# Attention in 16 heads on Trainium2: the probabilities of both query tiles of 14 heads turned by DMA, a subtraction moved to GpSimd and a reciprocal to VectorE

## The chip, the cores and the metric

The kernel runs on the 8 cores of one Trainium2 chip, each with its own part of the work and without any exchange. The metric is the device time of the slowest core in microseconds; smaller is better. TensorE (PE) multiplies and transposes, VectorE (DVE), ScalarE (ACT) and GpSimd (POOL) work elementwise, SyncE (SP) issues transfers to the core's 16 DMA engines.

## The reference

```python
x = x + attn_a(_layernorm(x), ...)   # linear attention, 16 heads
x = x + ffn(_layernorm(x), ...)
x = x + attn_b(_layernorm(x), ...)   # latent attention, 16 heads, below
x = x + ffn(_layernorm(x), ...)      # x: (2, 1024, 256)
...
scores = jnp.einsum('bhqd,bhkd->bhqk', q, k) * attn_scale
causal = jnp.tril(jnp.ones((s, s), dtype=bool))
scores = jnp.where(causal[None, None], scores, -jnp.inf)
probs = jax.nn.softmax(scores, axis=-1)
out = jnp.einsum('bhqk,bhkd->bhqd', probs, v)
out = out.transpose(0, 2, 1, 3).reshape(b, s, h * d_v)
return out @ w_proj
```

The change touches `attn_b` alone: for each of 16 heads the scores of the queries against 1024 keys, a causal softmax, and the product with the values.

## The kernel before

Four cores share a batch. Each has 256 query tokens as its own, in two tiles of 128: tile 0 sees 512 keys, tile 1 all 1024. The products that need more than one pass are written as sums of a high and a low part (`_hi`, `_lo`), the low one being the rest after rounding. The keys and values are latent (64 wide), so that a head's score needs its own query (`query(h)`), and its output is a sum over keys of probability times latent value (`values(h, i)`).

One head h goes through the engines so:

- TensorE: `scores(h, 1)` (6 matmuls of 128x512), `values(h - 3, ...)` (36 small matmuls), `turn_probs(h - 1, 0)` (4 transposes), `scores(h, 0)` (3 matmuls), `query(h + 2)` (5 matmuls).
- VectorE: `whole_half` and `masked_half` (the minimum, with the mask), `probs_rows_lo` (the rest of tile 1's probabilities after rounding to f16, 128x1024), `keep_output` (the output of head h - 3 times the inverse of the row sum), and `probs_lo` (the same rest for tile 0, after its transposition).
- ScalarE: `exps(h, i)` (the exponential, in PSUM for tile 1 and into SBUF for tile 0, with the row sum), `probs_hi` (tile 0's transposed probabilities rounded to f16), `copy_query`, `probs_rows_hi` (tile 1's probabilities rounded to f16, 128x1024).
- GpSimd: `head_in` and `split_query` (splits of weights and query), `invert_sums` (row sums to the power -1).
- SP: two DMA transposes a head, of `rows_hi` into `p_hi` and of `rows_lo` into `p_lo`, 128x1024 in f16 each, both of tile 1. Head 15 (`LAST`) has none: TensorE transposes it all.

So tile 1 is turned by DMA and tile 0 by TensorE. The `rows` buffers are two deep, `p_hi` and `p_lo` three (`PT`); the transposes of head h wait until the values of head h - 3 are done, and `values(h, 1)` waits for both transposes of head h. The order on each engine is the order of the calls in the code; semaphores with names such as `rows_hi_done` and `hi_turned` order the engines against each other. After head 15 the outputs are transposed and projected, and the last FFN follows.

In the profile `wide` is one large SBUF buffer, in which `o`, `rows_hi`, `rows_lo` and `probs` lie; `pair` and `one` are PSUM banks; `b_kq` are keys and queries.

Of the kernel before, what the change touches and what calls it, by code (L numbers as in the profile page):

```python
# [1133 lines left out]
def latent_attention_and_ffn(L):  # L1134
    nc = L.nc
    with ExitStack() as ctx:
# [26 lines left out]
        probs = L.w_proj.rearrange("p h n -> p (h n)")[:, 0:2 * BLOCKS * P].rearrange("p (h n) -> p h n", h=2)  # L1163
# [4 lines left out]
        rows_hi, rows_lo = (L.o[:, n:n + S].bitcast(F16).rearrange("p (h k) -> p h k", h=2)  # L1168
                            for n in (NOWN * H * RKV, NOWN * H * RKV + S))
# [18 lines left out]
        rows_hi_done, rows_lo_done = sem("rows_hi_done"), sem("rows_lo_done")  # L1188
# [19 lines left out]
        s_b = [[L.banks[4].unsqueeze(1)] * 2, [L.pair[0][:, :, :], L.pair[1][:, :, :]]]  # L1208
        q_b = L.banks[5]
        pt_b = [L.banks[0], L.banks[1], L.banks[6]]  # L1210
        o_b = L.banks[7]
# [6 lines left out]
        minus_one, minus_one_set = sb("minus_one", [P, NOWN]), sem("minus_one_set")  # L1218

        LAST = H - 1  # L1220
        on_pe = lambda h: (GROUPS - 1,) if h < LAST else (0, 1, GROUPS - 1)
        counted = lambda h, g: h + 1 + (on_pe(h).index(g) if h == LAST else 0)
        turns = lambda h: 16 * (h // 2 + 1)

# [23 lines left out]
        @block.gpsimd  # L1248
        def _(pool):
# [35 lines left out]
            def invert_sums(h):  # L1285
                for e in exp_done:
                    pool.wait_ge(e, h + 1)
                if h >= PT:
                    pool.wait_ge(o_kept, h - PT + 1)
# [3 lines left out]
            nc.gpsimd.memset(minus_one[:, :], -1.0).then_inc(minus_one_set, 1)  # L1293
            pool.wait_ge(minus_one_set, 1)
# [11 lines left out]
            for h in range(EARLY, H):  # L1306
# [11 lines left out]
        def _(dve):  # L1318
# [57 lines left out]
            def probs_lo(h, g):  # L1376
                blocks = slice(g * PER, (g + 1) * PER)
                dve.wait_ge(p_hi_done, counted(h, g))
                nc.vector.tensor_tensor(p_lo[:, h % PT, blocks, :], pt_b[g].rearrange("p (k n) -> p k n", n=P),  # L1379
                                        p_hi[:, h % PT, blocks, :], ALU.subtract).then_inc(p_lo_done, 1)  # L1380

            def probs_rows_lo(h):

                dve.wait_ge(rows_hi_done, h + 1)
                if h >= 2:
                    dve.wait_ge(lo_turned[h % 2], turns(h - 2))
                nc.vector.tensor_tensor(rows_lo[:, h % 2, :], s_b[1][h % 2].rearrange("p a n -> p (a n)"),  # L1387
                                        rows_hi[:, h % 2, :], ALU.subtract
                                        ).then_inc(rows_lo_done, 1)
# [31 lines left out]
            whole_half(0)  # L1421
            latents_lo(TPB - 2)
            latents_lo(TPB - 1)
            masked_half(0, 0)
# [4 lines left out]
            for h in range(1, H):  # L1429
                whole_half(h)  # L1430
                masked_half(h, 1)
                probs_rows_lo(h - 1)
                if h >= 3:
                    keep_output(h - 3)
                masked_half(h, 0)
                probs_lo(h - 1, GROUPS - 1)
            keep_output(H - 3)
            for g in on_pe(LAST):
                probs_lo(LAST, g)
            for n in range(NOWN):  # L1440
                keep_output(H - NOWN + n)
# [18 lines left out]
        def _(act):  # L1460
# [53 lines left out]
            def exps(h, i):  # L1514
# [5 lines left out]
                if h >= 2 and i == 0:  # L1520
                    act.wait_ge(pt_done, h - 1)
                src = s_b[i][h % 2]
                at = slice(first_block[i] * P, (first_block[i] + len(groups_of[i]) * PER) * P)
                dst = src if i == 1 and h < LAST else probs[:, h % 2, at].rearrange("p (a w) -> p a w", w=BANK)
# [4 lines left out]
            def probs_hi(h, g):  # L1529
                blocks = slice(g * PER, (g + 1) * PER)  # L1530
                act.wait_ge(pt_done, counted(h, g))
                if h >= PT:
                    act.wait_ge(pv_done, NOWN * (h - PT + 1))
                nc.scalar.activation(p_hi[:, h % PT, blocks, :], pt_b[g].rearrange("p (k n) -> p k n", n=P), ACT.Copy
                                     ).then_inc(p_hi_done, 1)

            def probs_rows_hi(h):

                act.wait_ge(exp_done[1], h + 1)
# [4 lines left out]
                nc.scalar.activation(rows_hi[:, h % 2, :], s_b[1][h % 2].rearrange("p a n -> p (a n)"), ACT.Copy).then_inc(rows_hi_done, 1)  # L1544
# [22 lines left out]
            for h in range(H):  # L1567
                for i in (0, 1) if h == 0 else (1, 0):
                    if h >= 1 and i == 0:
                        probs_hi(h - 1, GROUPS - 1)  # L1570
                        if h + 2 < H:
                            copy_query(h + 2)
                    exps(h, i)
                if h == 0:
                    absorbed.keep_outputs_hi(act, absorbed.NG - 1)
                if h < LAST:
                    probs_rows_hi(h)
                if h == 0:
                    copy_query(2)
            for g in on_pe(LAST):  # L1580
# [11 lines left out]
        def _(pe):  # L1592
# [53 lines left out]
            def scores(h, i, halves=range(NOWN)):  # L1646
# [5 lines left out]
                if h >= 1 and i == 0:  # L1652
                    pe.wait_ge(exp_done[0], h)
                elif h >= 2:
# [184 lines left out]
```

## Time and profile before

| | |
|---|---|
| median of 3 runs | 227.72 us (227.27 to 228.36) |
| the profiled execution, its own time | 227.97 us |
| span of its slowest core (core 6) | 226.2 us |
| spans of the 8 cores | 225.0 to 226.2 us |
| busy: PE, DVE, ACT, POOL | 93%, 69%, 57%, 41% |
| granted TensorE clock, mean of the cores | 0.985 to 1.000 |

Each time is in microseconds from the start of the span. The attention of the changed part runs from about 127 to 205 us. A busy engine is not for that reason the one that sets the pace; the chain of waits is followed back from the last instruction, at each step to what released it.

### The profile page before, as it was taken

How to read it: one execution, taken by the hardware profiler on the slowest of the kernel's cores; microseconds unless marked ns; L12 is line 12 of the kernel's file. 1: busy time of each engine (PE TensorE's matmuls, PEld its weight loads, DVE VectorE, ACT ScalarE, POOL GpSimd, SP SyncE). 2: the span in 40 equal slices, each digit the busy share in tenths (PEclk: the TensorE clock that was granted, in tenths of full speed). 3: DMA queues.
4: the chain of work that ended last, by engine and by line, in shares of the span. 5: the costliest groups of instructions: out<-in, count | busy, mean ns of one | idle time of the engine just before them, and what ended most of it. 6: DMA issues, size and time to landing. Idle time of an engine off the chain costs nothing.

```text
span 226.2 us, 4888 instructions; the slowest of 8 cores (225.0 to 226.2 us)
## 1 busy us (share of the span) xinstructions
PE 210.1 (93%) x1787; PEld 180.8 (80%) x1787; DVE 156.7 (69%) x393; ACT 128.6 (57%) x270; POOL 91.9 (41%) x157
## 2 busy tenths in 40 slices
PE   6769999888999999999999988999999999799994
PEld 6559988686888988887788666888888987699893
DVE  3655321896578365667879679999999999674453
ACT  2532766635534333344375379899899898643351
POOL 4417399443020000900465636775766745102000
PEclk9997999999999999999999999999999999999998
DMA  6979695001993000000000014959969799500001
GB/s 140 271 205 198 122 212 122 2 4 32 313 269 131 0 0 3 0 1 0 4 0 0 3 44 100 135 120 148 91 149 143 83 145 141 116 4 0 3 0 46
DMA packets 54776, 19.80 MB, mean 88 GB/s; under 512 B 44384, under 2 KB 54752, under 8 KB 54752
## 3 DMA queue, kind: packets, MB, share of 16 engines
q1 hardware_dynamic: 54752, 19.49, 44.6%
q8 instruction: 14, 0.23, 0.5%
q14 instruction: 10, 0.08, 0.1%
HBM read 11.36 MB, written 0.26 MB: 51 GB/s over the span
## 4 chain that ended last, share of the span: by engine, by line
DVE 24%; PE 18%; issue 5%; DMA 2%; POOL 1%; ACT 1%; DVEq 0%; POOLq 0%
DVE wide L1387 7%; DVE pair L1371 5%; DVE b_half_min L1362 4%; PE pair L1096 3%; DVE b_p_lo L1379 3%; PE pair L1754 2%; DMA b_p_lo<-wide 2%; PE pair L1611 2%; PE one L759 2%; PE one L1105 2%; PE one L1694 1%; PE pair L772 1%; DVE b_neg_max L1371 1%; DVE wide L1394 1%; PE pair L1600 1%
## 5 line engine op out<-in xcount | busy, mean ns | idle before, releaser
L1660 PE MATMUL pair<-b_kq 128*128 128x512 f32 x144 | 40.3, 405 | 2.2 <-DVE wide L1387 1.8
L1660 PEld LDWEIGHTS pair<-b_kq 128*128 128x128 f32 x144 | 24.7, 189 | 6.7 <-POOL b_kq L1282 1.5
L165 POOL TENSOR_TENSOR ln_var_eps<-ln_mv,eps 128x1 f32<-128x1 f32 (+3 forms) x13 | 2.6, 199 | 57.3 <-DVE ln_mv L158 57.2
L1694 PEld LDWEIGHTS one<-b_v,b_p_hi 128*128 128x128 f16 x384 | 17.4, 98 | 5.3 <-issue 5.3
L1694 PE MATMUL one<-b_v,b_p_hi 128*128 128x64 f16 x384 | 19.1, 193 | 1.4 <-DMA b_p_lo<-wide 1.4
L1525 ACT ACTIVATE pair<-pair,b_neg_max 128x1024 f32<-128x1024 f32 x15 | 16.3, 1088 | 5.8 <-DVE b_neg_max L1371 5.8
L1694 PE MATMUL one<-b_v,b_p_lo 128*128 128x64 f16 x192 | 18.5, 193 | 0.0
L1387 DVE TENSOR_TENSOR wide<-pair,wide 128x1024 f16<-128x1024 f32 x15 | 18.3, 1220 | 0.0
L967 PE MATMUL pair<-f_xt_hi,gu_hi 128*128 128x512 f32 x44 | 17.6, 400 | 0.3 <-ACT f_xt_hi L923 0.3
L930 ACT ACTIVATE f_gate<-pair,gate_s 128x512 f32<-128x512 f32 (+1 forms) x12 | 8.3, 689 | 16.8 <-PE pair L967 16.8
L967 PE MATMUL pair<-f_xt_hi,gu_lo 128*128 128x512 f32 x44 | 17.4, 396 | 0.0
L1694 PEld LDWEIGHTS one<-b_v,b_p_lo 128*128 128x128 f16 x192 | 17.0, 98 | 0.0
L873 DVE SCALAR_TENSOR_TENSOR f_hid<-pair,up_s,f_gate 128x512 f32<-128x512 f32 (+1 forms) x12 | 9.0, 748 | 9.5 <-ACT f_gate L930 9.5
L1544 ACT ACTIVATE wide<-pair 128x1024 f16<-128x1024 f32 x15 | 15.4, 1024 | 0.0
L933 ACT ACTIVATE f_h_hi<-f_hid 128x512 fp32r<-128x512 f32 (+1 forms) x12 | 7.6, 631 | 12.8 <-DVE f_hid L873 12.8
L1371 DVE CUSTOM_DVE_ANT_0 pair<-pair,mask,b_half_min 128x512 f32<-128x512 f32 x16 | 12.1, 759 | 2.7 <-PE pair L1660 0.5
L982 PE MATMUL one<-dn_hi,f_h_hi 128*128 128x256 f32 x48 | 13.5, 287 | 0.1
L967 PE MATMUL pair<-f_xt_lo,gu_hi 128*128 128x512 f32 x44 | 13.5, 395 | 0.0
L1290 POOL TENSOR_TENSOR b_r_sum<-b_row_sum,b_minus_one 128x2 f32<-128x2 f32 x16 | 11.1, 697 | 5.6 <-ACT wide L1525 5.6
L1280 POOL CAST b_kq<-b_q_raw 128x256 fp32r<-128x256 f32 x14 | 5.6, 399 | 19.1 <-ACT b_q_raw L1511 19.1
L982 PE MATMUL one<-dn_lo,f_h_hi 128*128 128x256 f32 x48 | 13.2, 281 | 0.0
L1525 ACT ACTIVATE wide<-pair,b_neg_max 128x512 f32<-128x512 f32 (+1 forms) x17 | 12.1, 711 | 1.0 <-DVE b_neg_max L1371 1.0
(221 smaller groups left out, 625.7 us busy)
## 6 DMA issues: line engine op xcount, KB each, us to landing
wide<-in_w_proj SPq DMA_DIRECT2D x1, 2048.0 KB, 13.7
wide<-in_w_dq_nope_t SPq DMA_DIRECT2D x1, 1536.0 KB, 8.1
x_res<-in_x SPq DMA_DIRECT2D x3, 256.0 KB, 6.6
wide<-in_gate_t SPq DMA_DIRECT2D x2, 320.0 KB, 6.3
wide<-in_up_t SPq DMA_DIRECT2D x2, 320.0 KB, 4.3
wide<-in_down_t SPq DMA_DIRECT2D x1, 640.0 KB, 6.1
w_dk<-in_w_dk_nope_t SPq DMA_DIRECT2D x1, 512.0 KB, 9.6
w_dv<-in_w_dv_t SPq DMA_DIRECT2D x1, 512.0 KB, 11.3
```

Of the source, the lines that this page charges most:

```text
L873: nc.vector.scalar_tensor_tensor(out=hid[rows, t % 2, :], in0=up[rows, :], scalar=L.up_s[rows, t:t + 1], in1=gate[rows, t % 2, :], op0=ALU ...
L930: nc.scalar.activation(gate[to, t % 2, :], g_b[t % 2][rows, :], ACT.Silu, scale=L.gate_s[rows, t:t + 1]).then_inc(gated, 1)
L967: mm = nc.tensor.matmul(dst, wt[:, kk, w], xt[:, kk, chunk(c)], start=(part == 0 and kk == 0 and n == 0), stop=(part == 1 and kk == KD - 1))
L982: mm = nc.tensor.matmul(y_of(i), h[:, t, i * P:(i + 1) * P], w[:, t, :], start=(t == 0 and n == 0 and i % 2 == 0), stop=(t == FT and n == ...
L1290: nc.gpsimd.tensor_tensor(r_sum[:, h % PT, :], row_sum[:, h % PT, :], minus_one[:, :], ALU.pow).then_inc(r_sum_done, 1)
L1362: nc.vector.tensor_reduce(half_min[:, h % 2:h % 2 + 1], s_b[1][h % 2][:, 0, :], AX_X, ALU.min).then_inc(half_min_done, 1)
L1371: nc.vector.tensor_tensor_reduce(out=s, in0=s, in1=L.mask[:, :, :].rearrange("p r n -> p (r n)"), scale=1.0, scalar=half_min[:, h % 2:h % ...
L1387: nc.vector.tensor_tensor(rows_lo[:, h % 2, :], s_b[1][h % 2].rearrange("p a n -> p (a n)"), rows_hi[:, h % 2, :], ALU.subtract).then_inc( ...
L1525: nc.scalar.activation(dst, src, ACT.Exp, scale=-1.0, bias=neg_max[:, h % 2, i:i + 1], accum_out=row_sum[:, h % PT, i:i + 1]).then_inc(exp ...
L1544: nc.scalar.activation(rows_hi[:, h % 2, :], s_b[1][h % 2].rearrange("p a n -> p (a n)"), ACT.Copy).then_inc(rows_hi_done, 1)
L1660: mm = nc.tensor.matmul(s_b[i][h % 2][:, a, :], q[:, h % 2, own], keys[:, a * CH:(a + 1) * CH], start=(n == 0), stop=(n == len(terms) - 1))
L1694: mm = nc.tensor.matmul(dst, pr[:, h % PT, first_block[i] + k, :], v16[:, k, v:v + RKV], start=(k == 0 and n == 0), stop=(k == last and n ...
```

## The change

For heads 0 to 13 (h below `BY_PE` = 14) the probabilities of both tiles are turned by DMA, in transposes of 12 blocks (128x1536) instead of 8. Tile 0's exponential still goes to SBUF; ScalarE rounds it there to the high rows, GpSimd subtracts for the low rows (two heads later in its program), and `invert_sums` is done by VectorE with a reciprocal. Head 14 keeps the old way (tile 1 by DMA, tile 0 by TensorE), head 15 is all TensorE's. `probs` lies in another part of the same buffer, `rows_hi` and `rows_lo` are longer, and tile 0's scores have two PSUM banks in turn instead of one. TensorE's `values` of head h - 3 stand behind `query(h + 2)`; at the end the turns of head 15's tile 1 stand ahead of the values of head 13.

```diff
-        s_b = [[L.banks[4].unsqueeze(1)] * 2, [L.pair[0][:, :, :], L.pair[1][:, :, :]]]
+        s_b = [[L.banks[4].unsqueeze(1), L.banks[6].unsqueeze(1)], [L.pair[0][:, :, :], L.pair[1][:, :, :]]]
...
@@ SP
             for h in range(LAST):
-                at = slice(0, TPB)
                 if h >= PT:
                     sp.wait_ge(pv_done, NOWN * (h - PT + 1))
...
-                    sp.wait_ge(rows_done, h + 1)
-                    sp.dma_start_transpose(turned[:, h % PT, at, :], rows[:, h % 2, :]).then_inc(signal[h % 2], 16)
+                    sp.wait_ge(rows_done[1], h + 1)
+                    if h < BY_PE:
+                        sp.wait_ge(rows_done[0], h + 1)
+                    n = BLOCKS if h < BY_PE else TPB
+                    sp.dma_start_transpose(turned[:, h % PT, 0:n, :], rows[:, h % 2, 0:n * P]).then_inc(signal[h % 2], 16)
@@ GpSimd
-                nc.gpsimd.tensor_tensor(r_sum[:, h % PT, :], row_sum[:, h % PT, :], minus_one[:, :], ALU.pow
-                                        ).then_inc(r_sum_done, 1)
+            def probs_rows_lo(h):
+
+                pool.wait_ge(rows_hi_done[0], h + 1)
+                if h >= 2:
+                    pool.wait_ge(lo_turned[h % 2], turns(h - 2))
+                nc.gpsimd.tensor_tensor(rows_lo[:, h % 2, columns(0)], probs[:, h % 2, columns(0)],
+                                        rows_hi[:, h % 2, columns(0)], ALU.subtract).then_inc(rows_lo_done[0], 1)
...
                 split_query(h)
-                if h >= 3:
-                    invert_sums(h - 3)
-            for h in range(H - 3, H):
-                invert_sums(h)
+                probs_rows_lo(h - EARLY)
@@ VectorE
+            def invert_sums(h):
+                for e in exp_done:
+                    dve.wait_ge(e, h + 1)
+                if h >= PT:
+                    dve.wait_ge(o_kept, h - PT + 1)
+                nc.vector.reciprocal(r_sum[:, h % PT, :], row_sum[:, h % PT, :]).then_inc(r_sum_done, 1)
...
@@ ScalarE
+                src = s_b[1][h % 2].rearrange("p a n -> p (a n)") if i == 1 else probs[:, h % 2, columns(0)]
+                nc.scalar.activation(rows_hi[:, h % 2, columns(i)], src, ACT.Copy).then_inc(rows_hi_done[i], 1)
@@ TensorE
             for h in range(H):
                 if h >= 1:
                     scores(h, 1)
-                    if h >= 3:
-                        values(h - 3, 1)
-                        values(h - 3, 0)
-                    turn_probs(h - 1, 0)
+                    if h > BY_PE:
+                        turn_probs(h - 1, 0)
                     scores(h, 0)
                 if h + 2 < H:
                     query(h + 2)
+                if h >= 3:
+                    values(h - 3, 1)
+                    values(h - 3, 0)
+            turn_probs(LAST, 1)
             values(H - 3, 1)
             values(H - 3, 0)
-            turn_probs(LAST, 1)
             turn_probs(LAST, 0)
```

SP's queue at the end of the heads, the last five transposes; the shape is that of the destination, in blocks of 128 columns. Before:

```order
L1245 DMA_TRANSPOSE b_p_lo<-wide 128x8x128 [waits b_rows_lo_done]
L1245 DMA_TRANSPOSE b_p_hi<-wide 128x8x128 [waits b_rows_hi_done,b_pv_done]
L1245 DMA_TRANSPOSE b_p_lo<-wide 128x8x128 [waits b_rows_lo_done]
L1245 DMA_TRANSPOSE b_p_hi<-wide 128x8x128 [waits b_rows_hi_done,b_pv_done]
L1245 DMA_TRANSPOSE b_p_lo<-wide 128x8x128 [waits b_rows_lo_done]
```

The same place now:

```order
L1252 DMA_TRANSPOSE b_p_lo<-wide 128x12x128 [waits b_rows_lo0_done,b_rows_lo1_done]
L1252 DMA_TRANSPOSE b_p_hi<-wide 128x12x128 [waits b_rows_hi0_done,b_rows_hi1_done,b_pv_done]
L1252 DMA_TRANSPOSE b_p_lo<-wide 128x12x128 [waits b_rows_lo0_done,b_rows_lo1_done]
L1252 DMA_TRANSPOSE b_p_hi<-wide 128x8x128 [waits b_rows_hi1_done,b_pv_done]
L1252 DMA_TRANSPOSE b_p_lo<-wide 128x8x128 [waits b_rows_lo1_done]
```

All but the last pair have grown from 8 blocks to 12, and the low one waits for VectorE's and for GpSimd's part of the rows.

ScalarE's queue for one head in the middle of the attention (`b_q_raw` is the copied query, `pair` a bank of scores, `wide` the SBUF rows). Before:

```order
L1525 ACTIVATE pair,b_row_sum<-pair,b_neg_max 128x1024 [waits b_r_sum_done,b_max1_done]
L1534 ACTIVATE b_p_hi<-one 128x512 [waits b_pv_done,b_pt_done]
L1511 ACTIVATE b_q_raw<-pair,row_scale 128x256 [waits b_q_lo_done,b_q_done]
L1525 ACTIVATE wide,b_row_sum<-pair,b_neg_max 128x512 [waits b_pt_done,b_r_sum_done,b_max0_done]
L1544 ACTIVATE wide<-pair 128x1024 [waits b_hi1_turned,b_exp1_done]
```

Now:

```order
L1543 ACTIVATE pair,b_row_sum<-pair,b_neg_max 128x1024 [waits b_r_sum_done,b_max1_done]
L1529 ACTIVATE b_q_raw<-pair,row_scale 128x256 [waits b_q_lo_done,b_q_done]
L1562 ACTIVATE wide<-pair 128x1024 [waits b_hi0_turned,b_exp1_done]
L1543 ACTIVATE wide,b_row_sum<-pair,b_neg_max 128x512 [waits b_rows_lo0_done,b_r_sum_done,b_max0_done]
L1562 ACTIVATE wide<-wide 128x512 [waits b_hi0_turned,b_exp0_done]
```

The copy of tile 0's transposed probabilities (L1534) is gone, the 1024 high rows have moved ahead of tile 0's exponential, and a copy of 512 columns from SBUF stands right behind it.

## Rows read from the trace of the kernel before

**Rows 1.** The page, parts 1 and 2: totals, and 40 slices of the span.

```profile
PE 210.1 (93%) x1787; PEld 180.8 (80%) x1787; DVE 156.7 (69%) x393; ACT 128.6 (57%) x270; POOL 91.9 (41%) x157
...
DMA  6979695001993000000000014959969799500001
```

**Rows 2.** Busy time in one head's stretch; then clock, DMA share, GB/s.

```profile
core 6: us, PE busy (x) PEld busy (x) DVE busy (x) ACT busy (x) POOL busy (x), PEclk, DMA share, GB/s
...
164.80:169.00 4.20, 4.20 (x56) 3.64 (x55) 4.06 (x9) 3.76 (x8) 2.87 (x6) 1.00 0.63 141
```

**Rows 3.** The chain of waits in one head: start, us, what.

```profile
149.61 0.68 DVE b_half_min L1362
...
151.24 1.08 DVE wide L1387
152.32 0.20 DVE wide L1394
...
153.26 0.55 DVE b_p_lo L1379
153.80 0.68 DVE b_half_min L1362
```

**Rows 4.** Timeline of ScalarE in one head: start, us, line, what.

```profile
148.19 0.59 ACT L1534 ACTIVATE b_p_hi<-one 128x512 f16<-128x512 f32 x1
148.89 0.48 ACT L1511 ACTIVATE b_q_raw<-pair,row_scale 128x256 f32<-128x256 f32 x1
149.26 0.69 ACT L1525 ACTIVATE wide<-pair,b_neg_max 128x512 f32<-128x512 f32 x1
149.84 0.20 ACT L1525 ACTIVATION_READ_ACCUMULATOR wide<-pair,b_neg_max 128x1 f32 x1
149.93 1.02 ACT L1544 ACTIVATE wide<-pair 128x1024 f16<-128x1024 f32 x1
```

**Rows 5.** Timeline of SP's queue, core 6: start, us of the issue.

```profile
133.58 1.34 SPq L1245 DMA_TRANSPOSE b_p_hi<-wide  x1
...
138.69 1.23 SPq L1245 DMA_TRANSPOSE b_p_hi<-wide  x1
...
144.12 1.97 SPq L1245 DMA_TRANSPOSE b_p_lo<-wide  x1
...
192.80 1.80 SPq L1245 DMA_TRANSPOSE b_p_hi<-wide  x1
194.64 1.31 SPq L1245 DMA_TRANSPOSE b_p_lo<-wide  x1
```

**Rows 6.** Transfers of 169 to 170 us, and of 141.6 to 191.6.

```profile
DMA packets 1038, 0.26 MB, mean 259 GB/s; under 512 B 1038, under 2 KB 1038, under 8 KB 1038
```

```profile
DMA packets 25319, 6.42 MB, mean 128 GB/s; under 512 B 25309, under 2 KB 25309, under 8 KB 25309
```

**Rows 7.** Issue to landing in us: issues of 159.41, 142.70 and 190.09.

```profile
b_p_hi<-wide SPq DMA_TRANSPOSE x1, 2.8
```

```profile
b_p_hi<-wide SPq DMA_TRANSPOSE x1, 4.2
```

```profile
b_p_lo<-wide SPq DMA_TRANSPOSE x1, 5.3
```

**Rows 8.** Timeline of SP's queue on core 3.

```profile
151.88 2.88 SPq L1245 DMA_TRANSPOSE b_p_lo<-wide  x1
154.86 2.03 SPq L1245 DMA_TRANSPOSE b_p_hi<-wide  x1
```

**Rows 9.** The chain of waits behind the last heads.

```profile
190.09 5.28 DMA b_p_lo<-wide
...
197.62 0.44 PE one L1675 x4
198.05 1.05 PE one L1694 x36
```

**Rows 10.** Groups of instructions by form, GpSimd: count, busy us, mean ns.

```profile
L1290 POOL TENSOR_TENSOR b_r_sum<-b_row_sum,b_minus_one 128x2 f32<-128x2 f32 x16 | 11.1, 697 | 5.6 <-ACT wide L1525 5.6
...
L301 POOL TENSOR_TENSOR w_lo<-w_raw,w_hi 128x512 fp32r<-128x512 f32 x3 | 4.1, 1376 | 3.1 <-ACT w_hi L462 3.1
```

More of the change, by code:

```diff
@@ L1187, in latent_attention_and_ffn @@
         pt_done, p_hi_done, p_lo_done = sem("pt_done"), sem("p_hi_done"), sem("p_lo_done")
-        rows_hi_done, rows_lo_done = sem("rows_hi_done"), sem("rows_lo_done")
+        rows_hi_done, rows_lo_done = ([sem(f"rows_{n}{i}_done") for i in range(NOWN)] for n in ("hi", "lo"))
         hi_turned, lo_turned = ([sem(f"{n}{i}_turned") for i in range(2)] for n in ("hi", "lo"))
@@ L1430, in _ @@
                 whole_half(h)
+                if h >= 3:
+                    invert_sums(h - 3)
                 masked_half(h, 1)
                 probs_rows_lo(h - 1)
+                masked_half(h, 0)
                 if h >= 3:
                     keep_output(h - 3)
[L1435 to L1438, printed above, removed]
+                if h - 1 == BY_PE:
+                    probs_lo(h - 1, GROUPS - 1)
+            invert_sums(H - 3)
+            for g in range(GROUPS):
                 probs_lo(LAST, g)
+                if g == 0:
+                    keep_output(H - 3)
             for n in range(NOWN):
+                if n == 0:
+                    invert_sums(H - NOWN)
+                    invert_sums(LAST)
                 keep_output(H - NOWN + n)
@@ L1520, in exps @@
                 if h >= 2 and i == 0:
-                    act.wait_ge(pt_done, h - 1)
+                    act.wait_ge(rows_lo_done[0], h - 1)
                 src = s_b[i][h % 2]
-                at = slice(first_block[i] * P, (first_block[i] + len(groups_of[i]) * PER) * P)
-                dst = src if i == 1 and h < LAST else probs[:, h % 2, at].rearrange("p (a w) -> p a w", w=BANK)
+                in_place = i == 1 and h < LAST
+                dst = src if in_place else probs[:, h % 2, columns(i)].rearrange("p (a w) -> p a w", w=BANK)
                 nc.scalar.activation(dst, src, ACT.Exp,
@@ L1531, in probs_hi, with probs_rows_hi @@
                 act.wait_ge(pt_done, counted(h, g))
-                if h >= PT:
-                    act.wait_ge(pv_done, NOWN * (h - PT + 1))
-                nc.scalar.activation(p_hi[:, h % PT, blocks, :], pt_b[g].rearrange("p (k n) -> p k n", n=P), ACT.Copy
+                act.wait_ge(pv_done, NOWN * (h - PT + 1))
+                nc.scalar.activation(p_hi[:, h % PT, blocks, :], turned_to(h, g).rearrange("p (k n) -> p k n", n=P), ACT.Copy
                                      ).then_inc(p_hi_done, 1)
-            def probs_rows_hi(h):
-                act.wait_ge(exp_done[1], h + 1)
+            def probs_rows_hi(h, i):
+                act.wait_ge(exp_done[i], h + 1)
                 if h == 0:
@@ L1568, in _ @@
                 for i in (0, 1) if h == 0 else (1, 0):
-                    if h >= 1 and i == 0:
+                    if i == 0 and h > BY_PE:
                         probs_hi(h - 1, GROUPS - 1)
+                    exps(h, i)
+                    if h >= 1 and i == 1 and h < LAST:
                         if h + 2 < H:
                             copy_query(h + 2)
-                    exps(h, i)
+                        probs_rows_hi(h, 1)
                 if h == 0:
                     absorbed.keep_outputs_hi(act, absorbed.NG - 1)
-                if h < LAST:
-                    probs_rows_hi(h)
+                    probs_rows_hi(h, 1)
+                if h < BY_PE:
+                    probs_rows_hi(h, 0)
                 if h == 0:
                     copy_query(2)
-            for g in on_pe(LAST):
+            for g in range(GROUPS):
                 probs_hi(LAST, g)
@@ L1651, in scores @@
                     pe.wait_ge(q_lo_done, h - EARLY + 1)
[L1652 to L1655 removed]
+                if h >= 2:
+                    pe.wait_ge(*((exp_done[0], h - 1) if i == 0 else (rows_lo_done[1], h - 1)))
                 own = slice(i * P, (i + 1) * P)
@@ L1689, in values @@
                 for k in range(last + 1):
-                    if k % PER == 0 and (i == 0 or h == LAST):
+                    if k % PER == 0 and (h == LAST or i == 0 and h >= BY_PE):
                         pe.wait_ge(p_lo_done, counted(h, groups_of[i][k // PER]))
```

52 lines of the change are left out of this document (24 added, 28 removed).

## The prediction

> **What bounds the kernel now.** I read the page first: TensorE is busy for 93% of the span, and the share of the 16 DMA engines is high in just the slices in which the attention of the last block runs, 24 to 34 [rows 1]. Then the busy time of one head in that stretch: in 4.20 us TensorE 4.20, VectorE 4.06, ScalarE 3.76, GpSimd 2.87 [rows 2]. TensorE's ends are modelled, so that a full TensorE does not say that it is the bound. The chain of waits says which it is: from head to head it runs through VectorE alone, half minimum, masked minimum, the low rows at 1.08, the kept output, the other masked minimum, and p_lo at 0.55, and comes round after 153.80 - 149.61 = 4.19 us [rows 3]. So VectorE sets the pace and TensorE has its work fitted in beside it. ScalarE's timeline shows what it does in a head: p_hi, the query copy, the exponential of tile 0 with its accumulator read, the high rows (1.02 us for 1024 columns) [rows 4].
>
> The fourth party is SP's queue with its two transposes of a head. Alone, a transpose of 128x1024 holds SP for 1.23 us, in close succession 1.31, with 0.04 us between 192.80 + 1.80 and 194.64 [rows 5]. Two a head are 2.6 of 4.19 us, so SP has slack now. The data moves at 1038 packets in a microsecond; 25319 packets in a stretch with 24 transposes are about 1055 a transpose, 1.0 us each [rows 6]. A transpose lands 2.8 us after its issue when nothing disturbs it. But nine of the 30 landed late, the first after 4.2 us, the last after 5.3 [rows 7]: one every (190.09 - 142.70) / 8 = 5.9 us, where the stream halts for some 2 us. Where such a halt meets an issue, SP is held too: 1.97 and 1.80 us for an issue of 1.26 on this core [rows 5], 2.88 and 2.03 one behind the other on core 3 [rows 8]. One of these halts is already on the chain: 5.28 us from the issue of the low part of head 13 to its use [rows 9].
>
> **The change, part by part.** *VectorE* loses p_lo of heads 0 to 13, 0.55 us on the chain, and gains a reciprocal of 128x2, which no row has; above it is bounded by the smallest operation of the neighbourhood, the kept output of 128x128 with 0.20 on the chain [rows 3], below by nothing. It stands between the half minimum and the masked one, where VectorE waits for the signal of the first anyway, so I take half of it, 0.1: VectorE could turn a head in 4.19 - 0.55 + 0.10, about 3.75.
>
> *ScalarE* loses p_hi, 0.59 us, and gains the high rows of tile 0, 128x512 from SBUF. Nearest rows: 0.59 for the 512 columns of p_hi, half of 1.02 below [rows 4]. It stands right behind the exponential it reads, so it waits for the accumulator read of 0.20 and its signal, which today's high rows, two instructions away from their exponential, do not: plus 0.1 to 0.2. ScalarE then needs 3.76 + 0.15, about 3.9 us a head.
>
> *GpSimd* loses the power of 0.70 us and gains a subtraction of 128x512 in SBUF; the nearest row is the 128x512 one with 1.38 us [rows 10]. 2.87 - 0.70 + 1.38 = 3.55, under ScalarE's. *TensorE* loses four transposes, 0.44 us [rows 9], and waits for others, so this is worth nothing by itself. By these four a head would take 3.9 instead of 4.19.
>
> *SP and the DMA* get half as much again: 28 transposes of 1536 columns in place of 1024, two stay as they are. An issue of 1536 columns has no row. From below it costs the same 1.23, if the time is fixed; from above 1.5 x 1.31 = 1.97. I take it as proportional, 1.5 x 1.26 + 0.04 = 1.93 us from one issue to the next, because on the row 192.80 a halt of the data lengthens the issue, so the issue hands out its work piece by piece and does not post one command. The data itself would take 1.5 x 1.0 us, less than the issue. Two a head are 3.86 us: SP alone is as full as ScalarE, before any halt. In "DMA: Bandwidth & Descriptors" of the Trainium skill, section on why a DMA increments its semaphore by 16, the older generations are said to push one command per tile of an SBUF-to-SBUF transpose, which would speak for the proportional price too.
>
> What is full cannot take in the halts. Nine late landings come from about eight halts. Each held SP by 0.54, 0.71, 0.81 and 1.66 us where it was issuing (the four issues of [rows 5] and [rows 8] less their undisturbed 1.26 and 1.22): 0.93 in the mean. SP will now always be issuing, so I charge 1.0 us for each of eight. Not all reaches TensorE at once: values(h) comes three heads after its scores, behind the transposes by about 2 us. Two halts use that up; from then on values waits and everything behind it (the scores of the next head, its exponential, its rows) comes later, but the buffers are deep enough (three of p_hi, two of rows) that SP never has to wait for rows again. So the end is worked out along SP's queue alone.
>
> **The sum.** Before, head 0's high part is issued at 133.58 and the last low part ends at 194.64 + 1.31 = 195.95 [rows 5]. After, heads 0 and 1 are still paced by ScalarE: the high part of head 0 is 0.6 us later for the added copy, that of head 1 at about 139.3 (138.69 before [rows 5], plus 0.6). Then 26 large issues x 1.93 = 50.2, two small 2.6, eight halts 8.0: 200.1. The landing follows 1.6 us behind the end of an issue (2.9 less 1.31), 201.7. TensorE's values of head 14 began at 198.05 before [rows 9] and now begin at 201.7: 3.65 us later. Behind them (output transposes, projection, the last FFN) nothing is changed. The profiled execution took 227.97 us (span 226.2 and 1.8 around it), 0.25 over the median 227.72: 227.97 + 3.65 = 231.6 there, **231.4 us** against the median.
>
> The new order at the end (turns of head 15 ahead of values(13), values behind the query) would have hidden part of the 5.28 us wait; I cost it at nothing, since the low part of head 14 then lands last and all of that work is done before it. If DMA isn't late, it is worth the wait that is left, below 1 us. The moved buffers and the second PSUM bank for tile 0's scores are cover that the pace never reaches: nothing.
>
> **The rivals.** *A. The transposes keep up* (0.18). Then ScalarE's 3.9 us a head is the pace: 13 x 0.29 = 3.8 us saved, 227.97 - 3.8 is 224.2, **224.0** on the median. It needs an issue of 1536 columns under about 1.6 us, or halts that don't hold SP. Against it: SP's 3.86 a head by proportion, and the four long issues. "Advanced Engine Details and Errata" of the Trainium skill, section X-Bar Transpose (TRN2), has transposes as fast as ordinary DMAs, 350 to 400 GB/s; by that a large one would take about 1.1 us of data and this rival would be the likely one. The row says 1038 packets of 256 B in a microsecond, some 265 GB/s, and SP's issue is slower still.
>
> *B. Break-even* (0.14). Issues at 1.5 x 1.23 and halts at 0.5: 26 x 1.885 + 2.6 + 4.0 from 139.3 end at 194.9, landed 196.5; with the order at the end, 226.5 to 228.5, **227.3**. It decides at halts of about 0.6 us each.
>
> *C. GpSimd's subtraction is late as well* (0.10). The low transpose needs it; if it falls behind the two query splits of the next head (0.7 us each way), every low issue starts up to 0.7 us later: 13 x 0.3 to 0.7 on top, **236**. Against it: GpSimd's 3.55 us of a head of 4.4, and the 1.93 us that SP spends on the high part first.
>
> The forecast itself, slower by the transposes, has 0.58. Its own bounds: blocks of 0.54 and issues of 1.885 give 226.6; issues of 1.97 + 0.04 and halts of 1.3 give 235.9; its own range is 227.5 to 235.5. The whole range, 225.0 to 235.5, leaves out most of A and of C. This kernel's runs tell 0.5% from no change, 1.1 us. Faster holds A and a part of B (0.22), the same most of B and the forecast's lowest end (0.13), slower the rest of the forecast, and C (0.65).
>
> **What the profile after would show.** Right: issues of b_p_hi and b_p_lo with 1.8 to 2.0 us each and SP without gaps; the share of the DMA engines over 1 in most heads; landings of 4 us and more as the rule; TensorE's values line released by DMA, and chain time on DMA instead of VectorE; 4.3 to 4.7 us a head from head 4 on; VectorE and ScalarE below 90% busy there. The first three heads faster than before, about 3.9. Wrong: issues near 1.3 us, no DMA wait before the last head, ScalarE without idle time (A); SP waiting for GpSimd (C). What would upset the sum most is the halts: their number goes with something that this profile doesn't name, and a kernel in which DMA never rests may meet more of them, or fewer.

## The result, and the profile after

The changed kernel takes 226.61 us (median of 20 runs, 224.44 to 230.36), the kernel before 227.38 us on the same chip (20 runs, 226.68 to 228.43): ratio 0.9956, 95% interval 0.9937 to 0.9976. That is 0.8 us less by the medians, not the 3.65 us more that was forecast. The ratio, and the counts of runs below, leave out slow executions (3 of the changed kernel's 20, in which three or four cores had mean clocks of 0.960 to 0.977), while the medians have them in. The profiled execution took 225.66 us, its slowest core 223.9.

The page's parts 1, 2 and 4 of the changed kernel, against [rows 1]:

```profile
PE 208.0 (93%) x1731; PEld 180.7 (81%) x1731; DVE 149.0 (67%) x395; ACT 129.4 (58%) x270; POOL 96.9 (43%) x154
...
PEclk9999999999999999999999996999999999998887
DMA  5997891003991000000000037999999999200001
...
PE 42%; DMA 5%; DVE 3%; issue 1%; ACT 1%; SPq 1%; DVEq 0%
```

The DMA engines are busy in every slice of the heads, as forecast, and yet the chain holds only 5% of DMA. The granted clock is below full in the last four slices, and in one at 134 us (told of at e10). The chain of waits inside the heads, core 1, answers to [rows 3]:

```profile
152.06 0.59 PE pair L1664 x5
152.65 1.07 PE one L1713 x36
153.71 1.51 PE pair L1679 x6
155.22 0.69 PE one L1679 x3
155.91 0.59 PE pair L1664 x5
```

`query`, `values`, `scores(h, 1)`, `scores(h, 0)`, and round again after 155.91 - 152.06 = 3.85 us, all of it TensorE's. On core 6 it was 4.19 us by VectorE. But the prediction had read one core alone. On core 0 of the kernel before, the chain of the same heads runs through TensorE alone:

```profile
152.71 1.07 PE one L1694 x36
153.77 0.47 PE one L1675 x4
...
156.90 1.07 PE one L1694 x36
```

It comes round after 156.90 - 152.71 = 4.19 us, with `turn_probs` (L1675, 0.47 us) in it. So TensorE and VectorE were equally full before, and the change took work from both: TensorE's head fell from 4.19 to 3.85 us with the four transposes gone (the scores take 2.20 us together instead of 2.07, hence not the whole 0.47). The busy time of 4 us there, against [rows 2]:

```profile
150.00:154.00 4.00, 4.00 (x52) 3.52 (x52) 3.62 (x11) 3.97 (x9) 3.61 (x7) 1.00 1.28 217
```

VectorE has fallen to 3.62 of 4.00; ScalarE is as full as TensorE, as the forecast's 3.9 us a head had it; GpSimd has 3.61. No transpose is on the chain there. The group of GpSimd's new subtraction, then the issues of both transposes by tile on core 1 (ns: least, median, most; first and last start), against [rows 5] and [rows 7]:

```profile
L1297 POOL TENSOR_TENSOR wide<-wide 128x512 f16<-128x512 f32 x14 | 16.3, 1162 | 6.2 <-ACT wide L1562 4.0
```

```profile
L1252 SPq DMA_TRANSPOSE b_p_hi<-wide x15: 1277/1413/2367, 131.7 to 187.7; - x15
```

```profile
L1252 SPq DMA_TRANSPOSE b_p_lo<-wide x15: 1269/1569/3497, 134.4 to 189.1; - x15
...
  PE one L1713: 3.1, 2
...
DMA to landing us min/median/max: 3.3/4.8/5.5
```

An issue of 12 blocks holds SP for 1.27 us at least and 1.41 or 1.57 in the median, not for 1.93. The landings of 4 us and more are there as forecast, but TensorE waited for the low parts only twice, 3.1 us together: 0.9 in a head at 183 us, and 2.2 at the end. Now the end of the attention. The chain on core 1, the slowest, against [rows 9]:

```profile
189.06 4.76 DMA b_p_lo<-wide
...
195.16 1.56 PE pair L1784 x14
...
207.14 6.69 PE pair L1096 x48
```

On core 3, at full clock:

```profile
187.75 4.37 DMA b_p_lo<-wide
...
193.47 1.56 PE pair L1784 x14
...
205.53 5.96 PE pair L1096 x48
```

And before, on its core 6:

```profile
199.10 1.56 PE pair L1764 x14
...
211.04 5.73 PE pair L1096 x48
```

The output transposes of the last tile (x14) start at 193.47 on core 3 and at 195.16 on core 1, against 199.10 before: 5.6 and 3.9 us earlier. Core 3 keeps it: its span is 220.7 instead of 226.2. Core 1, which is 1.7 us behind core 3 here already, doesn't: the same 48 matmuls of the last FFN take 6.69 us instead of 5.73, and its span is only 2.3 us shorter. The windows say why (third number from the end: the granted clock), changed kernel first, then before:

```profile
203.60:221.00 17.40, 16.69 (x123) 15.94 (x121) 8.45 (x22) 6.11 (x14) 0.90 (x3) 0.81 0.00 1
```

```profile
207.60:222.80 15.20, 14.59 (x123) 13.76 (x120) 7.80 (x20) 5.87 (x14) 0.84 (x3) 1.00 0.01 1
```

```profile
core 1: 223.9 us, clock 0.974
...
core 3: 220.7 us, clock 1.000
```

What TensorE did ahead of that is in the windows of core 1, and of core 6 before:

```profile
192.00:194.00 2.00, 0.05 (x2) 0.08 (x3) 1.24 (x4) 0.39 (x1) 0.00 (x0) 1.00 0.04 4
```

```profile
194.00:196.00 2.00, 0.57 (x19) 0.53 (x19) 1.59 (x5) 1.61 (x5) 0.07 (x1) 1.00 0.90 201
```

It stood still for (2.00 - 0.05) us, and 0.25 more in the window ahead, while the last low part was under way: 2.2 us. On the eight cores this wait is 1.5 to 2.3 us long, against 1.1 to 1.8 before (core 6: 1.4). It is longest on cores 0 and 1, the two that fall later, but not by much: core 6 waits for nearly as long and stays at 1.00. The wait of TensorE on core 6, and core 6's last FFN:

```profile
PE one L1713 <- DMA b_p_lo<-wide: 2.1, 1, 2.1
```

```profile
203.60:221.00 17.40, 14.22 (x114) 13.22 (x112) 7.82 (x20) 6.06 (x14) 0.82 (x2) 1.00 0.05 16
```

Over all runs the lower clock and the longer span go together. Before, the median core has a span of 224.5 us and the slowest 225.7, and in 62 runs (those that the experiments below are compared with, on three chips) no core's mean clock was under 0.98. After, in 17 runs, cores at 0.98 or more take 221.9 us in the median, cores below it 224.4; there were 32 such cores of 136, in 13 of the 17 runs, and they came mostly in neighbouring pairs such as 0 and 1. Of these 32 mean clocks 27 are 0.966 to 0.968 or 0.975; the profile's two cores, with the stretch at 0.81, have 0.974 and 0.975. So a core at full clock gains 2.6 us, and the slowest core, which is the metric, about 1.2 (224.5 against 225.7), or 0.8 by the 20 runs.

### The profile page after: what moved, and what is told of

Read it like the earlier page. It is cut to its first block, busy times and chain, and to the rows that moved or that the text cites. A ratio compares the mean times of both kernels' runs of the same rounds, so it can differ in the third digit from the quotient of the medians.

```text
span 223.9 us, 4776 instructions; the slowest of 8 cores (220.3 to 223.9 us)
## 1 busy us (share of the span) xinstructions
PE 208.0 (93%) x1731; PEld 180.7 (81%) x1731; DVE 149.0 (67%) x395; ACT 129.4 (58%) x270; POOL 96.9 (43%) x154
## 4 chain that ended last, share of the span: by engine, by line
PE 42%; DMA 5%; DVE 3%; issue 1%; ACT 1%; SPq 1%; DVEq 0%
PE pair L1679 12%; PE one L1713 7%; DMA b_p_lo<-wide 5%; PE pair L1096 4%; PE pair L1664 3%; PE pair L1774 2%; PE pair L1632 2%; PE one L1105 2%; PE one L759 2%; PE one L1679 2%; PE pair L772 1%; PE one L59 1%; PE pair L1621 1%; PE pair L1644 1%; PE pair L1784 1%
## 5 line engine op out<-in xcount | busy, mean ns | idle before, releaser
L1679 PE MATMUL pair<-b_kq 128*128 128x512 f32 x120 | 33.3, 417 | 0.9 <-DVE wide L1391 0.8
L1679 PEld LDWEIGHTS pair<-b_kq 128*128 128x128 f32 x120 | 21.9, 194 | 5.6 <-POOL b_kq L1289 1.0
L1297 POOL TENSOR_TENSOR wide<-wide 128x512 f16<-128x512 f32 x14 | 16.3, 1162 | 6.2 <-ACT wide L1562 4.0
L1364 DVE TENSOR_REDUCE b_half_min<-pair 128x1 f32<-128x512 f32 x16 | 11.1, 691 | 4.8 <-PE pair L1679 4.8
L880 DVE TENSOR_TENSOR f_h_lo<-f_hid,f_h_hi 128x512 fp32r<-128x512 f32 x10 | 8.2, 818 | 6.3 <-ACT f_h_hi L933 6.3
```

The source lines that it names most:

```text
L1297: nc.gpsimd.tensor_tensor(rows_lo[:, h % 2, columns(0)], probs[:, h % 2, columns(0)], rows_hi[:, h % 2, columns(0)], ALU.subtract).then_in ...
L1364: nc.vector.tensor_reduce(half_min[:, h % 2:h % 2 + 1], s_b[1][h % 2][:, 0, :], AX_X, ALU.min).then_inc(half_min_done, 1)
L1679: mm = nc.tensor.matmul(s_b[i][h % 2][:, a, :], q[:, h % 2, own], keys[:, a * CH:(a + 1) * CH], start=(n == 0), stop=(n == len(terms) - 1))
```

## The experiments

Two questions. Why are the transposes not the bound (issue price, halts)? And where does the rest of the gain go? My theory for the second: TensorE stands still while the last transposes land, and the lower clock follows from that. The rivals: the denser heads cause it, or any shift of the schedule does. The clocks below show two kinds of fall, and they have to be kept apart: a stretch at 0.50 (1.2 GHz) close behind a wait, and the long one at 0.81 in the last FFN. Every ratio is to the kernel before on the same chip. Two experiments are compared by their ratios, one per cent being 2.3 us.

### The price of an issue

**e8** issues each transpose of the kernel before as two of 4 blocks, the same data in twice the commands.

```diff
-        turns = lambda h: 16 * (h // 2 + 1)
+        turns = lambda h: 32 * (h // 2 + 1)
...
-                    sp.dma_start_transpose(turned[:, h % PT, at, :], rows[:, h % 2, :]).then_inc(signal[h % 2], 16)
+                    for b in range(0, TPB, HALF):
+                        sp.dma_start_transpose(turned[:, h % PT, b:b + HALF, :], rows[:, h % 2, b * P:(b + HALF) * P]
+                                               ).then_inc(signal[h % 2], 16)
```

> The kernel before with each DMA transpose of 8 blocks issued as two of 4 blocks. It prices the issue by its size. Theory 1 (an issue has a large fixed part: 8 blocks 1.23 us, 12 blocks 1.27 at the least): an issue of 4 blocks takes 1.1 to 1.2 us, SP is busy 4 x 1.2 = 4.8 us a head, and the heads slow from 4.19 to 4.8: 8 us slower. Rival (proportional, as I had it): 0.62 us each, the time as before.

Measured: 250.38 us, ratio 1.1014 (1.0983 to 1.1046). The line of the transposes, core 3 (the landing is that of both), and three of its pairs of issues in the heads:

```profile
L1246 SPq DMA_TRANSPOSE b_p_lo<-wide x30: 1221/1237/2442, 135.5 to 218.5; - x30
...
  PE one L1696: 17.5, 11
...
DMA to landing us min/median/max: 2.3/2.4/4.7
```

```profile
149.81 2.46 SPq L1246 DMA_TRANSPOSE b_p_hi<-wide  x2
152.32 3.62 SPq L1246 DMA_TRANSPOSE b_p_lo<-wide  x2
156.03 2.46 SPq L1246 DMA_TRANSPOSE b_p_hi<-wide  x2
```

4 blocks hold SP for 1.24 us, 8 blocks for 1.23 to 1.26 [rows 5], 12 for 1.27 at the least. From 4 to 12 blocks the price is one per command, not per block. Four commands a head are 4.9 us, and now SP is what the forecast had feared: TensorE waits 17.5 us for the low parts. I had expected 8 us from the issues alone, and 22.9 came. The head shown takes 6.2 us (156.03 - 149.81), with an issue held for 3.62 instead of 2.46: a full SP does pass the halts on. TensorE's waits also cost clock here (mean clocks down to 0.964); how the rest divides was not measured. "DMA: Bandwidth & Descriptors" of the Trainium skill, section on why a DMA increments its semaphore by 16, tells of one push command per tile in older generations. A price that grows with the tiles is not what these runs show.

**e2** gives the kernel before 12-block transposes, with four blocks of zeros that nobody reads; no engine's work changes but two clearings by GpSimd ahead of the heads.

```diff
-                at = slice(0, TPB)
+                at = slice(0, BLOCKS)
...
+            for rows in (rows_hi, rows_lo):
+                nc.gpsimd.memset(rows[:, :, S:ROWS], 0.0).then_inc(pad_done, 1)
```

> The kernel before with each DMA transpose grown from 8 to 12 blocks, 4 of them zeros that nobody reads, all else as before (two fills of zeros by GpSimd are added ahead of the heads). It prices the transfers alone. Theory 1 (an issue of 12 blocks takes 1.3 to 1.5 us, not 1.9): the heads go on at 4.19 us and the time is that of before within 0.5 us, except that the low part of head 13 lands later and may cost up to 1 us at the end. Rival (my prediction's price, 1.93 us an issue and 1 us a halt): 4.4 us a head, 3 to 4 us slower than before.

Measured: 228.47 us, ratio 1.004 (1.0018 to 1.0061), 0.9 us slower. The heads still turn in 4.19 us. By tile, and the wait on the chain at the end, core 7:

```profile
L1248 SPq DMA_TRANSPOSE b_p_lo<-wide x15: 1427/1581/3284, 135.0 to 195.1; - x15
```

```profile
195.06 3.45 DMA b_p_lo<-wide
```

Here the low parts hold SP for 1.43 us at the least and 1.58 in the median, far from 1.93; what half as much data again costs is 0.9 us, at the end. The proportional price is refuted by this run alone, and with it the 4.4 us a head that price and halts were to give: an SP with room takes the halts in.

### Where the rest of the gain went

**e1** and **e5** put work that nobody needs (transposes of the identity into a free PSUM bank: 24 take 2.62 us, 12 half of that) where TensorE otherwise waits for the last transposes. e1 has 24, e5 has 12 in the same place.

```diff
             turn_probs(LAST, 0)
+            keep_busy(L, L.banks[3], 24)
             values(H - 2, 1)
```

> The changed kernel with 24 transposes of the identity on TensorE ahead of the values of head 14, where it waits 4.3 us for the last transfer. Theory 1 (TensorE's idle time at the end of the heads is what the granted clock falls after, in the last FFN): no core shows less than 0.98 any more, the slowest core comes to about 222 us of span and the time to 224, some 1.5% under the kernel before. Rival (the clock falls from the load of all engines, whatever TensorE did just before): pairs of cores still show 0.967 to 0.975 in most runs, and the time stays at 226 to 227.

> The changed kernel with 12 identity transposes instead of 24 ahead of the values of head 14. With 24 TensorE was busy until 193.8 to 194.2 us, where the values had begun at 192.0 to 192.3 on the undisturbed cores of the changed kernel. Theory 1 (what counts is that TensorE does not idle before the last FFN, and 24 overshoot the wait): the values begin at 192.3 to 193, no core under 0.98, the time about 224.0, 1 us under the 24. Rival (the 24 are needed): clocks of 0.967 are back on some pair of cores and the time is 225 or more.

Measured: e1 224.99 us, ratio 0.9894 (0.987 to 0.9918); e5 225.09, 0.989 (0.9867 to 0.9914). Both have no core below 0.98 in 6 runs each, 96 cores. I had expected the 12 to be 1 us better than the 24; they are the same. The slowest core's chain in e5 has the same transfer, and behind it the 48 matmuls take what they took on core 3 (5.97 us). In the window of the wait TensorE is still for 0.6 us:

```profile
207.04 5.97 PE pair L1096 x48
```

```profile
192.00:194.00 2.00, 1.41 (x20) 1.21 (x18) 1.38 (x4) 0.53 (x1) 0.00 (x0) 1.00 0.02 4
```

More work for TensorE, 1.5 us less time, with nothing released earlier.

**e6** does the same 12 transposes elsewhere: in the last turn of the loop over heads, some 4 us before the wait.

```diff
+                if h == H - 2:
+                    pe.wait_ge(q_copied, H - EARLY)
+                    keep_busy(L, L.banks[5], 12)
                 if h >= 3:
                     values(h - 3, 1)
```

> The changed kernel with the same 12 identity transposes, but in iteration 14, where TensorE is busy without gaps, and none ahead of the values of head 14. Theory 1 (the idle wait is the cause): the clock falls on pairs of cores as in the changed kernel (granted 0.967 to 0.975), time 226 to 227.5. Rival (more work of TensorE, anywhere, holds the clock): as with the fill in the wait, no core under 0.98, time 225.

Measured: 226.95 us, ratio 0.9973 (0.9951 to 0.9996), the gain of the changed kernel and no more, and 1.9 us behind e5 on the same chip. But the expected fall did not come. A core was below 0.98 in 4 of 11 runs, always at 0.977 and never at 0.967, and no core of the profile has a stretch at 0.81. Instead four cores fall to half clock behind the wait; core 7, windows:

```profile
190.00:194.00 4.00, 1.86 (x47) 1.64 (x45) 2.71 (x8) 1.97 (x5) 0.00 (x0) 1.00 0.34 73
194.00:198.00 4.00, 4.00 (x51) 3.94 (x50) 0.60 (x2) 0.92 (x1) 0.00 (x0) 0.61 0.00 0
```

TensorE is busy for 1.86 of 4 us, still for 2.1, and then works at a granted 0.61 in the mean. So it is not the added work that keeps the clock up: the fill must lie in the wait. Its own time in the heads may also be part of the 1.9 us. And since TensorE's wait is open here (1.7 to 2.8 us on the eight cores) without any stretch at 0.81, a wait of that length is not enough for that kind of fall.

**e7** makes the kernel before stand still at that place: TensorE waits for four needless ScalarE copies ahead of the values of head 14.

```diff
+            for n in range(4):
+                act.wait_ge(pv_done, NOWN * (H - 2)) if n == 0 else act.wait_ge(idle_done, n)
+                nc.scalar.activation(ot_hi[:, 0, 0:KO - 1, :], probs[:, 0, 0:(KO - 1) * P].rearrange("p (k n) -> p k n", n=P), ACT.Copy).then_inc(idle_done, 1)
...
             turn_probs(LAST, 0)
+            pe.wait_ge(idle_done, 4)
             values(H - 2, 1)
```

> The kernel before, with TensorE made to wait ahead of the values of head 14 for four copies of 128x896 on ScalarE, one behind the other (about 3.7 us). Theory 1 (idle time of TensorE there is what the granted clock of the last FFN falls after): cores with 0.965 to 0.975 appear, which none of the profiled cores of the kernel before shows, and the time is longer than the wait explains: 231 + 2, say 233. Rival (the fall belongs to the changed kernel's load, DMA or otherwise): clocks stay at 0.985 and above, time about 230.5.

Measured: 234.38 us, ratio 1.0309 (1.0277 to 1.0342), 6.9 us slower. The chain and a window, core 1:

```profile
201.52 2.10 PE one L1698 x36
203.62 2.87 PE pair L1769 x14
206.49 1.05 PE one L1698 x36
```

```profile
202.00:206.00 4.00, 4.00 (x43) 4.00 (x41) 0.29 (x1) 0.80 (x1) 0.00 (x0) 0.50 0.02 4
```

The same 36 matmuls take 2.10 us and 1.05: behind the wait the granted clock is 0.50 (1.2 GHz) for a stretch on all eight cores. Of the 6.9 us the wait is about 3.5 (201.52 against 198.05 of [rows 9]), the two halved pieces 1.05 and 1.3 (2.87 against 1.56); about 1 us is not accounted for. So a wait of TensorE here costs its length and then the clock, without dense heads and without the changed transposes. For the fall to 0.50 the dense heads are not needed. The 0.81 did not show, so for that one e7 decides nothing.

**e9** takes the last transfer away instead: head 14 is turned by TensorE too, the last transposes are those of head 13.

```diff
-            for h in range(LAST):
+            for h in range(BY_PE):
                 if h >= PT:
...
-                probs_rows_lo(h - 1)
+                if h - 1 < BY_PE:
+                    probs_rows_lo(h - 1)
...
-                    probs_lo(h - 1, GROUPS - 1)
+                    for g in (GROUPS - 1, 0, 1):
+                        probs_lo(h - 1, g)
```

> The changed kernel with head 14 turned wholly by TensorE as head 15 is: no transfer is left whose landing the end of the heads waits for; 8 transposes more on TensorE (0.9 us), ScalarE and VectorE copy 1024 columns from PSUM in two pieces instead of one. No fill. Theory 1 (TensorE's idle wait for the last transfer is what the clock falls after): the values of head 14 begin at about 192, no core under 0.98, time 224 to 225. Rival (the fall has to do with the load of the heads just before): some pairs of cores at 0.97, time over 226.

Measured: 227.47 us, ratio 0.9995 (0.9977 to 1.0012). A miss. In 11 of 12 runs a core was below 0.98, at 0.970 to 0.977. Chain on core 3:

```profile
191.48 1.08 DVE b_p_lo L1381 x2
...
194.50 1.89 PE one L1720 x36
```

The wait for DMA became a wait of 2.3 us for VectorE, which makes the three low parts of head 14 one after the other, and the clock fell all the same, to half on four cores of the profile: 36 matmuls in 1.89 us instead of 1.06. So the half clock does not need a DMA wait.

### The other parts of the change

**e3** gives the inverse of the row sums back to GpSimd.

```diff
+                nc.gpsimd.tensor_tensor(r_sum[:, h % PT, :], row_sum[:, h % PT, :], minus_one[:, :], ALU.pow
+                                        ).then_inc(r_sum_done, 1)
...
-                nc.vector.reciprocal(r_sum[:, h % PT, :], row_sum[:, h % PT, :]).then_inc(r_sum_done, 1)
```

> The changed kernel with the row sums inverted by GpSimd as before (0.70 us a head) instead of by VectorE (0.15 us). GpSimd then has 3.2 + 0.7 us of a head of 3.85. Theory 1 (TensorE sets the pace at 3.85 us, the others have room): the same within 0.5%. Rival (GpSimd becomes the pace at 3.9 or more, with its waits 4.1): 1 to 3 us slower, and GpSimd busy without gaps in the heads.

Measured: 228.03 us, ratio 1.0026 (1.0003 to 1.0049), 1.6 us slower than the changed kernel. Chain, core 7:

```profile
149.60 0.70 POOL b_r_sum L1306
...
153.69 0.70 POOL b_r_sum L1306
```

GpSimd sets the pace, 4.09 us a head, which was the rival here and not what I held likely. Without the move to VectorE, GpSimd's subtraction would cost the gain.

**e4** puts `values(h - 3)` back between the two scores, one place earlier.

```diff
                     scores(h, 1)
+                    if h >= 3:
+                        values(h - 3, 1)
+                        values(h - 3, 0)
                     if h > BY_PE:
```

> The changed kernel with TensorE's values of head h - 3 back in their old place, between the two scores of head h. Theory 1 (TensorE is the pace, the order only shifts what waits): within 0.5 us of the changed kernel, perhaps 1 us slower since values may come 2 us sooner than their transfer in the heads whose transfer is late. Rival (the new place is what makes the transfers' lateness harmless): several waits on the low transfers in the heads and 3 us or more slower.

Measured: 227.92 us, ratio 1.0016 (0.9993 to 1.0038), 1.4 us slower than the changed kernel; my 0.5 to 1 was too little. Chain, core 0:

```profile
151.74 5.19 DMA b_p_lo<-wide
...
164.44 4.68 DMA b_p_lo<-wide
```

Now the halts reach TensorE in the middle of the heads. The later place is the slack that keeps them off.

**e12** is e5 with one PSUM bank for tile 0's scores, as before.

```diff
-        s_b = [[L.banks[4].unsqueeze(1), L.banks[6].unsqueeze(1)], [L.pair[0][:, :, :], L.pair[1][:, :, :]]]
+        s_b = [[L.banks[4].unsqueeze(1)] * 2, [L.pair[0][:, :, :], L.pair[1][:, :, :]]]
...
-                if h >= 2:
-                    pe.wait_ge(*((exp_done[0], h - 1) if i == 0 else (rows_lo_done[1], h - 1)))
+                if i == 0 and h >= 1:
+                    pe.wait_ge(exp_done[0], h)
+                elif h >= 2:
+                    pe.wait_ge(rows_lo_done[1], h - 1)
```

> As the one with 12 fills, with a single PSUM bank for tile 0's scores as before. Theory 1 (TensorE sets the pace and may not wait): scores(h, 0) then has to wait for the exponential of tile 0 of head h - 1, which ends ScalarE's part of the head, late: 0.2 to 0.5 us a head, 3 to 6 us slower. Rival (the second bank is cover that the pace never reaches, as I had it): 225.1 again.

Measured: 228.82 us, ratio 1.0058 (1.0028 to 1.0087), 3.8 us slower than e5. Chain, core 1, two heads:

```profile
150.94 1.07 PE one L1715 x36
...
156.88 0.80 ACT wide L1543 x2
...
159.33 1.07 PE one L1715 x36
```

(159.33 - 150.94) / 2 = 4.20 us a head, for on the chain TensorE's `scores(h, 0)` waits for tile 0's exponential, which now stands behind the 1024 high rows. The second bank, costed at nothing, carries all of the gain.

**e11** is e5 with the values of head 13 ahead of the turns again.

```diff
-            turn_probs(LAST, 1)
             values(H - 3, 1)
             values(H - 3, 0)
+            turn_probs(LAST, 1)
             turn_probs(LAST, 0)
```

> As the one with 12 fills, with the values of head 13 ahead of the turns of head 15's tile 1 again. Theory 1 (the low part of head 13 lands at about 188.4 us, when TensorE is there anyway, and the new order is worth nothing): 225.1 again. Rival (the new order hides a wait for that landing): 0.5 to 2 us slower, with a wait for b_p_lo ahead of the values of head 13.

Measured: 225.28 us, ratio 0.9905 (0.9882 to 0.9929); the interval holds e5's 0.989. The new order at the end is worth nothing that shows.

**e10** is e5 with 16 such transposes instead of 8 ahead of the heads, where the changed kernel's profile shows another fall, on cores 1 and 6; window of 132 to 136 us, core 1:

```profile
132.00:136.00 4.00, 3.11 (x12) 2.49 (x13) 2.93 (x6) 3.44 (x7) 3.75 (x7) 0.79 0.54 123
```

```diff
-            keep_busy(L, L.banks[3], 8)
+            keep_busy(L, L.banks[3], 16)
```

> As the one with 12 fills at the end, and 16 instead of 8 identity transposes ahead of head 0's loop, where two cores of the changed kernel's profile fell to 1.2 GHz at 134 us. If idle time there is the cause as at the end, no core shows such a stretch at 130 to 140 us, and the slowest core gains up to 1 us: 224.3. If the fill only delays the first query, 0.9 us slower on all cores: 226.

Measured: 224.18 us (223.69 to 224.5, 4 runs), ratio 0.9852 (0.9829 to 0.9874). It beats both kernels: 3.4 us under the one before, 2.4 under the changed one. That the fall at 134 us is what it removes is not shown. Its profile has none on any core, but neither has that of e5, and the two intervals overlap.

## Why the prediction was wrong

**The step that failed is SP's price for a transpose of 12 blocks.** I took it as proportional, 1.93 us from issue to issue; it is 1.27 at the least and 1.41 to 1.57 in the median, since a command of 4, 8 or 12 blocks costs 1.2 to 1.3 us at the least (e8, e2). By the medians, 26 issues are 26 x 1.49 = 38.7 us and not 50.2. The inference was bad: a row where a halt lengthens the issue shows that an issue can be held up, not that its undisturbed time goes with the size. The lower bound of 1.23 stood in the text and was the right end.

**The halts** were charged 8 x 1.0 us because a full SP can't take them in. With 2.98 us of issues in a head of 3.85, SP has 0.87 us of slack a head, 12 us over 14 heads. Halts still come (issues of up to 3.5 us, landings of up to 5.5), but of them TensorE saw 3.1 us on core 1, 2.2 of these at the end. Where SP is full (e8) they do add up, so that this step failed with the price and not by itself. e4 shows that the gain also needs the later place of `values`, which I had costed at nothing.

**The engines** came out about right: VectorE off the chain, ScalarE near 3.9 us, GpSimd's subtraction 1.16 where I took 1.38, the reciprocal 0.14. What sets the pace is none of them but TensorE with 3.85. **That was the second step that failed:** I had read core 6, where the chain is VectorE's, and said that TensorE waits for others and that losing four transposes is worth nothing. On core 0 the chain before was TensorE's own, 4.19 us with those transposes in it, and without them it is 3.85. **The second bank** "nothing": 3.8 us (e12). I had judged it against a pace that SP would set; against TensorE's it is the condition of the gain. **The order at the end** at nothing was right (e11).

**Rival A** (0.18, 224.0 us) had the right condition, an issue under 1.6 us, and nearly the right pace, though by ScalarE and not by TensorE. That e10 with 224.18 ends close to its number is luck, as e10 has fills that A had not. The changed kernel didn't come out there because of something no rival had: while the last transposes land TensorE stands still, for longer than before, and on some cores the clock falls afterwards. So the time of 226.61, near rival B's, has another cause than B: it isn't halts, but a gain of 2.6 us on a core, half of it given back by the slowest. e1 and e5 show that filling the wait gives 1.5 us and that no core is then below 0.98; e6, e7 and e9 show that an open wait can bring half clock behind it. That the 0.81 comes from the wait as well is likely but not shown: e6 and e9 have the wait and not the 0.81. "Behind them nothing is changed" was true of the instructions and false of their speed.

**Open.** What brings the 0.81 in the last FFN on pairs of cores, ten microseconds behind the wait. e3, e4, e6 and e9 leave a wait open too, and their profiles have no such stretch, only some cores at half clock close behind it. The changed kernel as it stands was not run again beside the experiments, so that a part of the chip or the occasion in the 0.81 is not excluded. Why, among cores with waits of about 2 us and more, some fall and some don't: none fell behind waits of 1.8 us or less (the kernel before, e1, e5), all eight did behind e7's. What causes the halts. Whether e9 with a faster VectorE end would win was not tried.

## What to carry to other kernels

Before costing a bigger transfer by its size, look whether the issue has a fixed price: fewer, larger commands are then nearly free, and splitting them is dear. Read the chain on several cores before calling one engine the pace: two engines can be equally full, and the work that a change takes from each then counts. When a pace gets faster, ask which wait stands next to it and whether TensorE has work in that wait; a few useless transposes there can be worth more than the order of the useful ones (1.5 us in e5, against nothing that shows in e11). A buffer or a place in the order is costed against the pace that will hold after the change, under each rival, and not under the forecast alone.

## What the runs showed of the hardware

- GpSimd subtracts 128x512 into f16 in 1.16 us and raises two numbers a partition to a power in 0.70; VectorE inverts them in 0.14.
